# A state-space scan cut in sub-chunks of 64 steps instead of 128, with its links scanned transposed

### What does this kernel compute?

```python
# x: (16, 64, 32, 32) fp32
x = x + dct2d(group_norm(x))
u = tokens(group_norm(x))                            # (16, 1024, 64)
z0, x0, z, xBC, dt = split(u @ in_proj_w.T)
dt = softplus(dt + dt_bias)
xs, B, C = split(silu(causal_conv4(xBC)))            # 64, 32, 32 channels
def step(h, t):                                      # h: (16, 4 heads, 16, 32)
    h = h * exp(dt[t] * A) + dt[t] * xs[t] * B[t]    # A = -exp(A_log)
    return h, h @ C[t]                               # + D * xs
y = rms_norm(scan(step) * silu(z)) * norm_w
out = concat([silu(z0) * x0, y]) @ out_proj_w.T
x = x + out * squeeze_excite_gate(mean(out))
```

### What was edited?

The decays are taken inside 64 steps: one unit now covers 128 steps of both images and holds for each head 64 x 64 decays of two sub-chunks, one in partitions 0 to 63 and one in 64 to 127, so a pair has 8 units instead of 16. The states link 16 sub-chunks: 15 links instead of 7. Their scan runs with 128 partitions of (image, channel) and 32 state columns; VectorE then turns the result in 32 x 32 blocks for `state_y`. The link decays come from a new small product (`totals`) and an exp on ScalarE instead of a copy on GpSimd. `main` is split in the first halves of the chunks and, later, the second halves (`main_late`). The last pair's order is changed on all engines, and the store values of the pair before the last are computed at the very end.

```diff
...
 CHUNKS = LEN // CHUNK
-LINKS = CHUNKS - 1
 SUB = CHUNK // 2
+SUBS = 2 * CHUNKS
...
             def main(n, v):
 
-                i, b = divmod(v, 2)
-                pool.wait_ge(l_ready, UNITS * n + v + 1)
-                nc.gpsimd.tensor_tensor(gmat[v % GMATS][:, :, :], gmat[v % GMATS][:, :, :],
-                                        cbs[:, b, i, :].unsqueeze(1).to_broadcast([P, HEADS, CHUNK]), ALU.mult)\
+                pool.wait_ge(l_ready, CHUNKS * n + v + 1)
+                nc.gpsimd.tensor_tensor(gmat[v][:, :, :, :], gmat[v][:, :, :, :],
+                                        cbs[:, :, v, :].unsqueeze(2).to_broadcast([P, 2, HEADS, SUB]), ALU.mult)\
                     .then_inc(gp_ready, 1)
...
             def step(n, p):
                 norm(n + 1, 0)
-                decay(n)
                 x_dt(n)
                 residual(n + 1, 1 - p)
                 main(n, 3)
+                norm(n + 1, 1)
+                direct_add(n, 0)
                 main(n, 7)
-                direct_add(n, 0)
-                norm(n + 1, 1)
-                main(n, 11)
                 direct_add(n, 1)
-                main(n, 15)
...
-                dve.wait_ge(s_done, n + 1)
+                dve.wait_ge(s_done, 2 * n + 2)
                 dve.wait_ge(dec_ready, n + 1)
-                nc.vector.tensor_tensor_scan(st[0:STROWS, :, :].rearrange("p a c -> p (a c)"),
-                                             st_dec[0:STROWS, :, :].rearrange("p a c -> p (a c)"),
-                                             bsm[0:STROWS, 0:CH * LINKS],
-                                             0.0, ALU.mult, ALU.add).then_inc(st_ready, 1)
-
-            def state_y(n):
-
-                dve.wait_ge(e_ready, 2 * n + 2)
-                for s in range(2):
-                    skip = (1 - s) * CHUNK
-                    cols = slice(s * HALF + skip, (s + 1) * HALF)
-                    dve.wait_ge(yi_done, 2 * n + s + 1)
-                    nc.vector.tensor_tensor(e_ch[:, cols], ba[:, s, skip:], e_ch[:, cols], ALU.mult)\
-                        .then_inc(t1_ready, 1)
+                nc.vector.tensor_tensor_scan(st[:, :, :].rearrange("p a k -> p (a k)"),
+                                             st_dec[:, :, :].rearrange("p a k -> p (a k)"),
+                                             bsm[:, 0:STATE * LINKS], 0.0, ALU.mult, ALU.add).then_inc(scanned, 1)
+                dve.wait_ge(scanned, n + 1)
+                nc.vector.transpose(st_t[:, :, :], st[:, :, :].rearrange("p a k -> p k a")).then_inc(st_ready, 1)
...
-                    i, b = divmod(v, 2)
                     if v == 0:
-                        dve.wait_ge(cbs0_ready, 2 * n + 2)
-                        dve.wait_ge(cbs_ready, 2 * n + 2)
-                    dve.wait_ge(l_ready, UNITS * n + v + 1)
-                    if v >= GMATS:
-                        dve.wait_ge(yp_done, CHUNKS * n + (v - GMATS) // 2 + 1)
-                    nc.vector.tensor_tensor(gmat[v % GMATS][:, :, :],
-                                            diff_banks[v % 4].rearrange("p (h i) -> p h i", h=HEADS),
-                                            cbs[:, b, i, :].unsqueeze(1).to_broadcast([P, HEADS, CHUNK]), ALU.mult)\
+                        dve.wait_ge(cbs0_ready, n + 1)
+                        dve.wait_ge(cbs_ready, n + 1)
+                    dve.wait_ge(l_ready, CHUNKS * n + v + 1)
+                    nc.vector.tensor_tensor(gmat[v][:, :, :, :],
+                                            diff_banks[v % 4].rearrange("p (b h i) -> p b h i", b=2, h=HEADS),
+                                            cbs[:, :, v, :].unsqueeze(2).to_broadcast([P, 2, HEADS, SUB]), ALU.mult)\
                         .then_inc(g_ready, 1)
...
             state(PAIRS - 1)
             y_norm(PAIRS - 2, 1)
             main(PAIRS - 1, range(0, 2))
-            state_y(PAIRS - 1)
-            main(PAIRS - 1, range(2, 8))
+            state_y(PAIRS - 1, 0)
+            state_y(PAIRS - 1, 1)
+            main(PAIRS - 1, range(2, 7))
+            gated_y(PAIRS - 1, 1, 0)
             out_mean(PAIRS - 2)
-            main(PAIRS - 1, range(8, 10))
+            gated_y(PAIRS - 1, 1, 1)
             out_relu(PAIRS - 2)
-            main(PAIRS - 1, range(10, 11))
-            gated_y(PAIRS - 1, 1, 0)
-            main(PAIRS - 1, range(11, 14))
-            out_gated(PAIRS - 2, 0, PAIRS // 2 - 1)
-            main(PAIRS - 1, range(14, 16))
-            gated_y(PAIRS - 1, 1, 1)
             y_norm(PAIRS - 1, 0)
             y_norm(PAIRS - 1, 1)
+            out_gated(PAIRS - 2, 0, PAIRS // 2 - 1)
             out(PAIRS - 1, 1, PAIRS // 2 - 1)
 
         @block.scalar
...
                 nc.scalar.activation(ex[:, :], sums_ps, ACT.Exp).then_inc(ex_ready, 1)
+                act.wait_ge(zeroed, 1)
+                act.wait_ge(totals_done, m + 1)
+                nc.scalar.activation(st_dec[:, :, 1:LINKS],
+                                     total_ps[:, 1:LINKS].unsqueeze(1).to_broadcast([P, STATE, LINKS - 1]), ACT.Exp)\
...
-            def project_mlp(m, s):
+            def project_z0(m, s):
                 if s == 0:
                     pe.wait_ge(dct_ready, m + 1)
-                else:
-                    pe.wait_ge(l_ready, UNITS * m)
-                cols = slice(s * HALF, (s + 1) * HALF)
-                mm((fa, bb)[s][:, 0, :], W["z0"], u[:, cols], start=True, stop=True)
+                elif later(m):
+                    pe.wait_ge(g_ready, products(m - 1, 4))
+                mm((fa, bb)[s][:, 0, :], W["z0"], u[:, s * HALF:(s + 1) * HALF], start=True, stop=True).then_inc(z0_done, 1)
+
+            def project_x0(m, s):
                 if s == 0:
-                    pe.wait_ge(l_ready, UNITS * m)
-                mm((fa, bb)[s][:, 1, :], W["x0"], u[:, cols], start=True, stop=True).then_inc(zx_done, 1)
+                    pe.wait_ge(l_ready, CHUNKS * m)
+                elif later(m):
+                    pe.wait_ge(g_ready, products(m - 1, 5))
+                mm((fa, bb)[s][:, 1, :], W["x0"], u[:, s * HALF:(s + 1) * HALF], start=True, stop=True).then_inc(x0_done, 1)
...
+
+                pe.wait_ge(total_ready, m + 1)
+                if m + 1 < PAIRS:
+                    pe.wait_ge(nb_ready, 2 * m + 3)
+                mm(total_ps, C["sel"][0:GCOLS, :], total[:, :, :].rearrange("p k t -> p (k t)"), start=True, stop=True)\
+                    .then_inc(totals_done, 1)
 
...
             def cb(n, b):
 
-                for s in range(2):
-                    pe.wait_ge(ct_loaded[b], 16 * n + 16)
-                    if b == 0:
-                        pe.wait_ge(xbt_ready, n + 1)
-                    else:
-                        pe.wait_ge(cbs0_ready, 2 * n + s + 1)
-                    for j in range(CHUNKS // 2):
-                        t = slice((s * CHUNKS // 2 + j) * CHUNK, (s * CHUNKS // 2 + j + 1) * CHUNK)
-                        last = mm(bb[:, s, j * CHUNK:(j + 1) * CHUNK], xbc[b][:, t], ct[b][:, t], start=True, stop=True)
-                    last.then_inc(cb_done, 1)
-
-            def state(n):
-
-                x_at, parts_at = 2 * n + 2, n + 1
-                pe.wait_ge(zeroed, 1)
-                pe.wait_ge(xd2_ready, x_at)
-                pe.wait_ge(part_ready, parts_at)
-                for j in range(LINKS):
+                pe.wait_ge(ct_loaded[b], 16 * n + 16)
+                pe.wait_ge(xbt_ready, n + 1)
+                for q in range(SUBS):
+                    k, t = divmod(q, 2)
+                    steps = slice(q * SUB, (q + 1) * SUB)
+                    last = mm(bb[t * SUB:(t + 1) * SUB, b, k * SUB:(k + 1) * SUB], xbc[b][:, steps], ct[b][:, steps],
+                              start=True, stop=True)
+                last.then_inc(cb_done, 1)
+
+            def state(n, t):
+
+                if t == 0:
+                    pe.wait_ge(xd2_ready, 2 * n + 2)
+                    pe.wait_ge(part_ready, n + 1)
+                else:
+                    pe.wait_ge(s_done, 2 * n + 1)
+                r = slice(t * SUB, (t + 1) * SUB)
+                for k in range(CHUNKS - t):
                     for b in range(2):
-                        entering = bsm[BROW[b]:BROW[b] + STATE, 0:CH * LINKS].rearrange("p (a k) -> p a k", k=LINKS)
-                        last = mm(entering[:, :, j],
-                                  xbt[b][:, j, BROW[b] - TROW[b]:BROW[b] - TROW[b] + STATE], xd2[:, b, j, :], start=True, stop=True)
+                        at = BROW[b] - TROW[b]
+                        last = mm(entering[(1 - b) * CH:(2 - b) * CH, :, 2 * k + t], xd2[r, b, k, :],
+                                  xbt[b][r, k, at:at + STATE], start=True, stop=True)
                 last.then_inc(s_done, 1)
...
+                    for j in range(1 - s, CHUNKS):
+                        q = s * CHUNKS + j
                         for b in range(2):
-                            last = mm(ba[b * CH:(b + 1) * CH, s, j * CHUNK:(j + 1) * CHUNK], st[:, :, i - 1],
```

(182 more changed lines are left out.)

127 lines of the change are left out of this document (64 added, 63 removed).

### What does the profiler show before the change?

One profiled execution on the slowest core, in us unless ns is written; L12 is line 12 of the kernel. 1 busy time (PEld: TensorE's weight loads), 2 busy tenths in 40 slices (PEclk: granted clock), 3 DMA queues, 4 the chain that ended last, 5 costly groups with the idle time before them and its releaser, 6 DMA issues.

```text
span 381.2 us, 7211 instructions
## 1 busy us (share of the span) xinstructions
PE 335.1 (88%) x2752; PEld 193.8 (51%) x2752; DVE 279.8 (73%) x547; ACT 235.7 (62%) x393; POOL 117.9 (31%) x124
## 2 busy tenths in 40 slices
PE   3459998999899998999899989999899989989652
PEld 1124664465554755466455654475446554565310
DVE  3645678849787887778796987788786978575652
ACT  1034676675866686775866686586766587675621
POOL 3400257014530346015610355023700364033400
PEclk9859999999999999999999999999999999998966
DMA  8973122410260224212060225113131224020211
GB/s 278 193 180 95 41 58 52 118 33 12 57 168 14 86 57 94 73 39 88 31 167 14 86 57 124 57 28 113 32 82 29 70 58 110 15 84 2 57 56 56
DMA packets 24946, 29.19 MB, mean 77 GB/s; under 512 B 19024, under 2 KB 19024, under 8 KB 24912
## 3 DMA queue, kind: packets, MB, share of 16 engines
q1 hardware_dynamic: 24912, 28.73, 28.9%
HBM read 8.67 MB, written 4.19 MB: 34 GB/s over the span
## 4 chain that ended last, share of the span: by engine, by line
PE 73%; DVE 12%; ACT 9%; issue 2%; POOL 2%; DMA 1%; DVEq 0%; POOLq 0%
PE bb L1007 8%; PE fa L971 8%; PE fa L972 7%; PE ba L1096 6%; PE fa L936 4%; PE fa L930 4%; DVE gmat L601 4%; PE ba L1104 4%; PE fa L961 4%; PE ba L1115 3%; PE bb L1070 3%; DVE stats L408 3%; PE fa L953 2%; PE bb L953 2%; ACT td L816 2%
## 5 line engine op out<-in xcount | busy, mean ns | idle before, releaser
L368 POOL TENSOR_TENSOR gmat<-gmat,cbs 128x512 f32<-128x512 f32 x32 | 40.6, 1270 | 39.2 <-ACT gmat L810 39.2
L601 DVE TENSOR_TENSOR gmat<-bb,cbs 128x512 f32<-128x512 f32 x64 | 42.1, 681 | 9.7 <-ACT bb L810 9.4
L1096 PE MATMUL ba<-gmat,xdt 128*32 128x128 f32 x1024 | 40.2, 280 | 7.1 <-POOL gmat L368 3.7
L328 POOL TENSOR_TENSOR gs<-gs,mhalf 128x1 f32<-128x1 f32 x16 | 8.8, 548 | 105.4 <-DVE gs L419 105.4
L810 ACT ACTIVATE bb<-bb 128x512 f32<-128x512 f32 x64 | 34.9, 574 | 6.2 <-PE bb L1070 6.2
L1096 PEld LDWEIGHTS ba<-gmat,xdt 128*32 128x32 f32 x1024 | 25.0, 110 | 23.9 <-issue 23.9
L971 PE MATMUL fa<-uu,conv_w 128*128 128x512 f32 x64 | 34.1, 614 | 0.0
L1007 PEld LDWEIGHTS bb<-ct,xbc 128*128 128x128 f32 x256 | 30.4, 192 | 5.4 <-issue 5.2
L972 PE MATMUL fa<-uu,conv_w 128*128 128x512 f32 x64 | 32.6, 591 | 0.0
L1007 PE MATMUL bb<-ct,xbc 128*128 128x128 f32 x256 | 31.7, 277 | 0.0
L781 ACT ACTIVATE xbc<-fa,wgt 128x512 f32<-128x512 f32 x32 | 21.8, 682 | 14.7 <-PE fa L972 14.2
(11 more groups left out here) (141 smaller groups left out, 714.7 us busy)
## 6 DMA issues: line engine op xcount, KB each, us to landing
uu<-u SPq DMA_DIRECT2D x32, 256.0 KB, 4.3
x_in<-in_x SPq DMA_DIRECT2D x8, 512.0 KB, 5.4
ystack<-mlp SPq DMA_DIRECT2D x16, 256.0 KB, 3.7
out<-res SPq DMA_DIRECT2D x8, 512.0 KB, 2.8
rrow<-in_rrows SPq DMA_DIRECT2D x4, 512.0 KB, 8.4
ct<-xbc SPq DMA_DIRECT2D x16, 128.0 KB, 2.3
lrow<-in_lrows SPq DMA_DIRECT2D x2, 512.0 KB, 10.1
wgt<-in_weight SPq DMA_DIRECT2D x1, 803.5 KB, 7.0
```

Of the source, the lines that this page charges most:

```text
L368: nc.gpsimd.tensor_tensor(gmat[v % GMATS][:, :, :], gmat[v % GMATS][:, :, :], cbs[:, b, i, :].unsqueeze(1).to_broadcast([P, HEADS, CHUNK]) ...
L601: nc.vector.tensor_tensor(gmat[v % GMATS][:, :, :], diff_banks[v % 4].rearrange("p (h i) -> p h i", h=HEADS), cbs[:, b, i, :].unsqueeze(1) ...
L1096: last = mm(ba[r:r + 2 * HDIM, s, j * CHUNK:(j + 1) * CHUNK], xdt[:, b, i, pair, odd * 2 * HDIM:(odd + 1) * 2 * HDIM], gmat[(2 * i + b) % ...
```

### How long did it take before?

| | |
|---|---|
| time, median of 3 runs | 384.18 us (382.33 to 384.92) |
| the profiled execution: its time; its span | 382.98 us; 381.2 us |
| PE busy (matmul) | 335.1 us, 88% |
| PEld busy (weight load) | 193.8 us, 51% |
| DVE (VectorE) busy | 279.8 us, 73% |
| ACT (ScalarE) busy | 235.7 us, 62% |
| POOL (GpSimd) busy | 117.9 us, 31% |
| chain that ended last, by engine | PE 73%, DVE 12%, ACT 9%, issue 2%, POOL 2%, DMA 1% |
| exp of one decay unit on ACT, 128x512 (L810) | 0.574 to 0.595 us, 16 in a pair |
| product of one unit on DVE, 128x512 (L601) | 0.68 us, 12 in a pair |
| product of one unit on POOL, 128x512 (L368) | 1.27 us, 4 in a pair |
| scan over the links on DVE, 96x448 (L575) | 1.083 us, once in a pair |

### What did the forecast say?

TensorE was taken as the bound in the steady part: plus 5.0, minus 4.7 us a pair, about plus 2 us over seven pairs, and minus 5 us in the last pair, gave 382 us, range 368 to 400.

### Did it help?

Run time went up by 4.2%.

With the change the kernel takes 398.96 us (median of 4 runs, 396.02 to 401.35); the kernel before took 383.83 us (median of 4, 382.33 to 384.92). The ratio is 1.042, 95% interval 1.036 to 1.048: 4% slower.

The account below looks back on a forecast made before the run.

Parts of the forecast that it names:

- TensorE waited some 2 us a pair for the units, so about 2 us is won: Steady part: halving the decay units removes 8 exps and 6 VectorE products a pair, winning about 2 us of TensorE waiting.
- The price of the small instructions: TensorE, per pair: more small instructions add 2.5 us in `main`, 1.5 in `state`, 1 in `state_y`, plus 5.0 in all.
- The strongest rival: TensorE: small instructions keep old spacing, `main` costs 4 us more, `state` and `state_y` 5, `cb` saves nothing; about 410 us.
- The last pair: End of the kernel: its waits for decay units and before the store work, which moves to the end, save 5 us.
- The 2.08 us: Last pair: counted as a wait before the store work that moves to the end, part of the minus 5 us.

### Why was the prediction wrong?

**The outcome and its cause.** The forecast was 382 us, with slower at 36% (its terms, 384.2 + 2 - 5, give 381); measured were 398.96 us against 383.83. The main cause is an order on ScalarE. The second norm of the next pair stands ahead of the exp of unit 5 (of 8), its factors are not ready, and in each pair ScalarE waits 1.29 us or more, and TensorE then 0.6 to 1.8 us for the product of that unit. With that exp moved ahead of the norm, and nothing else changed, the kernel took 384.50 us, 0.2% from the kernel before (interval -0.1 to +0.5%). In six steady periods the move took 7.7 us of idle time and 2.8 us of busy time from TensorE. The order is not all that was wrong, for 384.50 us is still no gain: a lower clock, waits that were not there before, and pauses stood against what the change saved.

**"TensorE waited some 2 us a pair for the units, so about 2 us is won": this step failed.** It took the wait for a cost of the number of units. In the six steady periods TensorE waited 9.8 us for the products of the units before and 8.4 us after, so some 0.2 us a pair was won. A pair needed fewer of these products, but the norm's chain between them did not get shorter, and the new place of the norm in ScalarE's order put the whole of it ahead of unit 5. In the changed kernel ScalarE's order is `main(n, range(4, 5))`, then `norm2(m)`; before, the norm stood behind `main(n, range(6, 12))`. The trace before shows that the factors came only at 230.4 us, 12 us after the stage began; the sum never set these two against each other.

**The clock was left out altogether.** In the six steady periods the granted clock was 1.00 before and 0.93 after, that is, TensorE ran at 1.2 instead of 2.4 GHz for part of the time, mostly late in the stage of the decay units and in the projections behind it: the first projection (of dt, 8 instructions) took 1.08 us in five of the seven pairs and 0.64 us in two; before, it took 0.61 us in all seven. The wait isn't the only reason: with the wait gone the clock was still 0.94, and the kernel before went to 0.95 and from 383.1 to 386.4 us when half the columns of its exponents were left out.

Its price can be read twice, each time as an estimate. With the order of the changed kernel, and two useless products a pair put into the gap where TensorE waits, the whole kernel took 400.41 us, but its one steady period at full clock took 42.35 us; the changed kernel took 44.34 us at 0.93. That is 2.0 us a period, or 12 of the 13.2 us that the six periods lost. With the exp moved and 1.9 us a pair of useless products spread over the stage, the times were 389.63 to 414.83 us, but three periods in a row at full clock took 41.60 us, against a mean of 42.59 with the move alone. By subtraction the full-clock period is 39.7 us, so low clock and pauses cost about 2.9 us a period there. No run of a whole kernel kept the clock up, so the clock's part is priced by single periods and the order's part by whole runs. The two overlap: the move on ScalarE also took 2.8 us of busy time. Why the clock falls in this stage stays open.

**The price of the small instructions was too high.** Read at full clock, from the start of a group to the start of the next, as sums for a pair (`diff` builds the exponents, `cb` the C-B products, `main` multiplies by x dt, `state` sums the chunks, `state_y` applies the entering state):

| | before us | after us | forecast | measured |
|---|---|---|---|---|
| `diff` | 16 x 0.22 = 3.5 | 8 x 0.24 = 1.9 | -1.7 | -1.6 |
| `cb` | about 3.8 | 2 x 1.08 = 2.2 | -1 | -1.6 |
| `main` | 8 x 0.58 = 4.6 | 16 x 0.35 = 5.6 | +2.5 | +1.0 |
| `state` | 0.9 | 1.06 + 0.93 = 2.0 | +1.5 | +1.1 |
| `state_y` | 1.9 | 1.8 | +1 | -0.1 |

Together -1.2 us, where the forecast had +2.3. Part of the error is in the readings of before: the time of a group holds the tail of its last instruction, so 16 instructions of `main` in 0.65 us are 0.040 us each, but the next group starts after 0.58 us, 0.036 each; and `cb` took 2.02 and 1.78 us, not twice 1.78. The strongest rival, that the small instructions keep the old spacing and cost 9 us a pair, was refuted: `main` came every 0.022 us and `state_y` every 0.015 us. So TensorE itself has less to do after the change, as the estimated full-clock period of 39.7 us against 42.14 also says. The kernel is slower in spite of it.

A sentence of the Trainium skill bears on this. The page "TensorE: Matmul & The Clock Gate", section "Back-to-back issue gap", gives an issue floor of about 25 ns for matmuls of 1 to 64 columns. By it 256 instructions of `main` would take 6.4 us and the 120 of `state_y` 3.0 us, estimates; this trace has 5.6 and 1.8 us, so here the measurement decides.

**Waits and pauses were added that the sum did not have.** The transposed states are ready later: in each pair TensorE waited 0.51 us for VectorE's transpose of 0.99 us, and 0.34 us for the decayed x. In three of the six steady periods it also waited 0.4 to 0.5 us for the gate of the pair before, and in all six together it paused 2.4 us for nothing that the profile shows. None of these waits and pauses is in the six periods before. They come to 8.8 us, or 1.5 us a period.

**The last pair gave nothing, where 5 us were forecast.** From the last dt projection to the end it takes 63.6 instead of 63.9 us. From the end of the last turn to the end of the span, 47.2 us (334.04 to 381.2) became 44.1 (350.15 to 394.2): that stretch got 3 us shorter. The 16.75 us from the projection to there became 19.6, part of it at half clock and with the second halves of the chunks in it. So the end did get shorter, by 3 us rather than 5, and another stage took it back; which part of the new order gave the 3 us was not run apart. The 2.08 us that the forecast counted as a wait before the store work were that work: VectorE computed the store values for 2.30 us from 361.06, and TensorE waited 2.50 us for the product behind them.

### What carries over to other kernels?

Where engines work in fixed order and the work of two stages is interleaved by position, halving one stage's instructions moves the other stage's waits: set each wait in the new order against the time at which its input comes, on every engine, before counting what is saved. Time taken off the bounding engine's instructions may not be won: here TensorE had less to do in two kernels, by the sums of their instructions, and the clock fell in both. Look at the granted clock by stretch, before and after. And a wait behind which the engine finds a queue of small jobs is cheap to mend by order: here one exp ahead of one norm was worth 14.5 us.

### What did the runs show of the hardware, and was not expected?

- Instructions on disjoint blocks of the array (32 rows x 32 columns, 64 moving columns, fp32) came every 0.015 us; 64 rows x 32 columns, four blocks of columns in the same rows, every 0.022 us; 64 rows x 64 columns with 32 moving columns every 0.033 us. With 128 rows x 32 columns it was 0.036 us.
- The kernel before, given less TensorE work, got slower: 12 us less work, 3.3 us more time, clock 1.00 to 0.95 in the steady periods.
- The kernels with twice as many TensorE instructions (some 5000) have pauses of TensorE in the midst of a stream, of up to 2.3 us, for nothing that the profile shows: 2.4 us in all in the profile of the changed kernel, 0.2 us in that of the kernel before. Their times also scatter more: 396.0 to 401.4 and, with the exp moved and three fillings a pair, 389.6 to 414.8 us, against 382.3 to 384.9. The traffic of the instruction queue was 0.64 MB against 0.36 MB. That the one comes of the other was not tested.
